# One gather ahead of the accumulation's gate, and a first leftover split by VectorE

## The edit

In each chunk GpSimd issues two gathers instead of one ahead of the accumulation's gate, and one instead of two behind it; the gathers themselves, the gate and the two low passes are the same. In the first chunk alone, the leftover's low part is a VectorE subtraction in place of a negated copy by ACT and the accumulating DMA; VectorE makes the leftover product first, and TensorE multiplies the leftover after both other passes of layer 1. From the second chunk on the counts of the semaphores follow that.

```diff
             def add_leftover(i, k):
-                pool.wait_ge(z5_minus_ready, 2 * i + k + 1)
+                pool.wait_ge(z5_minus_ready, 2 * i + k)
...
             gathers(0)
             gathers(1)
-            add_leftover(0, 0)
             store_group(1)
...
-                gathers(0, 0, 1)
+                gathers(0, 0, 2)
                 add_products(i, 0)
-                gathers(0, 1, 3)
+                gathers(0, 2, 3)
                 low(i, 0, 3)
                 gathers(0, 3, 4)
                 low(i, 0, 5)
...
-                gathers(1, 0, 1)
+                gathers(1, 0, 2)
                 add_products(i, 1)
-                gathers(1, 1, 3)
+                gathers(1, 2, 3)
                 low(i, 1, 3)
                 gathers(1, 3, 4)
                 low(i, 1, 5)
...
# VectorE, products16
+                if exists(i, k, 2):
+                    dve.wait_ge(z5_low_here, 16 * (2 * i + k - 1))
+                elif exists(i, k, 1):
+                    dve.wait_ge(z5_low_first, 1)
                 if exists(i, k, 1):
-                    dve.wait_ge(z5_low_here, 16 * (2 * i + k))
                     dve.wait_ge(z5h_ready, 2 * i + k)
...
+            products16(0, 0)
             products1(0, 0, 0)
-            products16(0, 0)
             products1(0, 0, 1)
+            dve.wait_ge(z5h_ready, 1)
+            dve.tensor_tensor(z5_parts[64:128, :], z5, z5_parts[0:64, :].bitcast(F32),
+                              op=ALU.subtract).then_inc(z5_low_first, 1)
...
# ACT, high16
                 if exists(i, k, 1):
-                    act.wait_ge(mm1_done, 3 * (2 * i + k - 1) + 2)
-                act.activation(z5_parts[64:128, :], z5, ACT.Copy, scale=-1.0).then_inc(z5_minus_ready, 1)
+                    act.wait_ge(mm1_done, 3 if isinstance(i, int) and 2 * i + k == 1 else 3 * (2 * i + k - 1) + 2)
+                    act.activation(z5_parts[64:128, :], z5, ACT.Copy, scale=-1.0).then_inc(z5_minus_ready, 1)
...
# TensorE, apart16 and the first chunk
-                pe.wait_ge(z5_low_here, 16 * (2 * i + k + 1))
+                if exists(i, k, 1):
+                    pe.wait_ge(z5_low_here, 16 * (2 * i + k))
+                else:
+                    pe.wait_ge(z5_low_first, 1)
...
             pair1(0, 0, 0)
-            apart16(0, 0)
             pair1(0, 0, 1)
+            apart16(0, 0, end=True)
             keep_awake(2)
```

More of the change, by code:

```diff
@@ L153, in build @@
         z1_ready, z5_ready, z5h_ready = sem("z1_ready"), sem("z5_ready"), sem("z5h_ready")
-        z5_minus_ready, z5_low_here = sem("z5_minus_ready"), sem("z5_low_here")
+        z5_minus_ready, z5_low_first, z5_low_here = sem("z5_minus_ready"), sem("z5_low_first"), sem("z5_low_here")
         z2_ready, high_ready = sem("z2_ready"), sem("high_ready")
@@ L651, in _, with pair1 @@
         def _(pe):
-            def pair1(i, k, j):
+            def pair1(i, k, j, end=False):
                 if j == 0 and exists(i, k, 1):
@@ L660, in pair1, with apart16 @@
                                          z[:, SLOT1[j], a, half * HALF:(half + 1) * HALF],
-                                         start=(j == 0 and a == 0), stop=(j == 1 and a == 1))
+                                         start=(j == 0 and a == 0), stop=(end and a == 1))
                 last.then_inc(mm1_done, 1)
-            def apart16(i, k):
+            def apart16(i, k, end=False):
                 pe.wait_ge(z5h_ready, 2 * i + k + 1)
-                pe.wait_ge(z5_low_here, 16 * (2 * i + k + 1))
+                if exists(i, k, 1):
+                    pe.wait_ge(z5_low_here, 16 * (2 * i + k))
+                else:
+                    pe.wait_ge(z5_low_first, 1)
                 for half in range(2):
                     last = pe.matmul(ps1[:, half, :], w5_parts[:], z5_parts[:, half * HALF:(half + 1) * HALF],
-                                     start=False, stop=False)
+                                     start=False, stop=end)
                 last.then_inc(mm1_done, 1)
@@ L726, in phase @@
                 if not last:
-                    pair1(i, k + 1, 1)
+                    pair1(i, k + 1, 1, end=True)
                 for p in PE_ORDER[1:-1]:
```

## The computation

```python
e = stack([tbl_f[ids[:, f]] for f in range(32)], axis=1)        # 1024 x 32 x 64
def cin(h, h0, W, b):                                           # W: 128 x (Hn * 32)
    return relu(einsum('bhd,bmd,ohm->bod', h, h0, W.reshape(128, Hn, 32)) + b)
x1 = cin(e, e, W1, b1)
direct2 = cin(x1[:, :64], e, W2, b2)
z = sum(concatenate([x1[:, 64:], direct2], axis=1), axis=-1)
h = relu(concatenate([z, dense_ctx], axis=1) @ W_top1 + b_top1)
h = relu(h @ W_top2 + b_top2)
y = h @ W_top3
```

## Where the time went without the edit

| | |
|---|---|
| median of 3 runs | 2172.46 us (2170.96 to 2172.71) |
| the profiled execution: its own time, its span | 2174.89 us, 2173.2 us |
| busy: PE, DVE, ACT, POOL | 95%, 94%, 78%, 69% |
| TensorE waiting for GpSimd's low pass (PE ps L678 <- POOL z_low L336) | 69.1 us in 63 waits |
| GpSimd's gate waiting for TensorE (POOL gates L316 <- PE ps L678) | 143.6 us in 62 waits |
| chain that ended last: PE, POOL | 60%, 26% |
| a chunk in the chain (two successive low passes ending, 1021.99 and 1054.33) | 32.34 us |

### Its profile

How to read it: one execution, slowest core, us unless ns; L and a number is a source line. 1 busy time by engine, 2 the same in 40 slices (tenths; PEclk the granted TensorE clock), 3 DMA queues, 4 the chain that set the end, 5 groups by cost and what they waited for, 6 DMA issues and landing times.

```text
span 2173.2 us, 27356 instructions
## 1 busy us (share of the span) xinstructions
PE 2056.6 (95%) x6876; PEld 1295.0 (60%) x6876; DVE 2043.7 (94%) x914; ACT 1695.9 (78%) x5007; POOL 1507.8 (69%) x835
## 2 busy tenths in 40 slices
PE   4899999999999999999999999999999999999998
PEld 1465666666666666666666665666666666666654
DVE  2799999999999999999999999999999999999991
ACT  1688788888788788788888887788888888888882
POOL 4577777677777677677777777777767777777330
PEclk9999999999999999999999999999999999999999
DMA  5788787788788788788778788788778778778760
GB/s 175 184 219 204 189 216 204 194 216 207 194 207 209 196 204 222 194 198 217 198 193 224 201 195 205 199 193 227 199 193 219 202 195 221 202 193 215 204 129 0
DMA packets 124160, 426.92 MB, mean 196 GB/s; under 512 B 25601, under 2 KB 25985, under 8 KB 115826
## 3 DMA queue, kind: packets, MB, share of 16 engines
q1 hardware_dynamic: 92562, 322.24, 55.4%
q0 software_dynamic: 31584, 104.51, 22.5%
HBM read 195.97 MB, written 12.60 MB: 96 GB/s over the span
## 4 chain that ended last, share of the span: by engine, by line
PE 60%; POOL 26%; issue 7%; DMA 3%; ACT 2%; DVE 1%; SPq 1%; POOLq 0%; ACTq 0%; DVEq 0%
PE ps L678 49%; POOL z_low L336 13%; PE ps L659 10%; POOL gathered L302 9%; POOL zs L328 2%; POOL gates L316 1%; DMA gathered<-in_table,row_no 1%; ACT ps L550 1%; ACT z_high L585 1%; DVE z L490 1%; PE ps L767 1%; DVE z_low L451 0%; DMA x_arr<-x 0%; SPq L227 0%; DMA rot<-field_rows 0%
## 5 line engine op out<-in xcount | busy, mean ns | idle before, releaser
L585 ACT ACTIVATE z_high<-z 128x2048 fp32r<-128x2048 f32 x320 | 606.6, 1911 | 133.3 <-DVE z L490 131.7
L302 POOL DMA_INDIRECT gathered<-in_table,row_no x256 | 584.5, 2283 | 65.8 <-issue 61.1
L336 POOL TENSOR_TENSOR z_low<-z,z_high 128x2048 fp32r<-128x2048 f32 x128 | 591.1, 4618 | 56.2 <-PE ps L678 36.1
L550 ACT ACTIVATE ps<-ps,b_sb 128x64 f32<-128x64 f32 x2048 | 596.8, 319 | 9.0 <-PE ps L678 8.9
L490 DVE TENSOR_TENSOR z<-x_arr,rot 128x2048 f32<-128x2048 f32 x256 | 580.1, 2287 | 21.8 <-DMA x_arr<-x 19.9
L490 DVE TENSOR_TENSOR z<-x_arr,rot_ps 128x2048 f32<-128x2048 f32 x256 | 573.0, 2278 | 3.0 <-ACT rot_ps L599 1.8
L678 PE MATMUL ps<-z_high,w_high 128*128 128x512 f32 x1280 | 487.0, 461 | 69.1 <-POOL z_low L336 69.1
L451 DVE TENSOR_TENSOR z_low<-z,z_high 128x2048 fp32r<-128x2048 f32 x192 | 476.9, 2484 | 28.9 <-ACT z_high L585 28.9
L550 ACT ACTIVATION_READ_ACCUMULATOR ps<-ps,b_sb 128x1 f32 x2048 | 493.8, 241 | 0.0
L659 PE MATMUL ps<-z,w_sb 128*128 128x512 f32 x1024 | 464.5, 597 | 6.4 <-ACT ps L550 4.4
L678 PE MATMUL ps<-z,w_sb 128*128 128x512 f32 x1024 | 463.0, 595 | 3.7 <-DVE z L490 3.7
(11 more groups left out here) (53 smaller groups left out, 1237.8 us busy)
## 6 DMA issues: line engine op xcount, KB each, us to landing
rot<-field_rows SPq DMA_DIRECT2D x256, 512.0 KB, 6.2
x_arr<-x SPq DMA_DIRECT2D x128, 512.0 KB, 8.0
x_arr<-x SPq DMA_DIRECT2D x256, 256.0 KB, 6.2
zs<-z POOLq DMA_DIRECT2D x64, 1024.0 KB, 12.0
fields<-field_rows SPq DMA_DIRECT2D x63, 512.0 KB, 10.0
leftover<-field_rows SPq DMA_DIRECT2D x64, 256.0 KB, 3.6
z_parts<-leftover POOLq DMA_DIRECT2D x64, 256.0 KB, 3.6
field_rows<-gathered POOLq DMA_DIRECT2D x62, 128.0 KB, 4.4
```

The source lines that it names most:

```text
L302: pool.indirect_dma_start(gathered[:, j * D:(j + 1) * D], None, table, bass.IndirectOffsetOnAxis(ap=row_no[:, part, n:n + 1], axis=0)).the ...
L336: pool.tensor_tensor(z2_low[:, LOW_SLOT[p], :, :], z[:, SLOT2[p], :, :], z2_high[:, HIGH_SLOT[p], :, :].bitcast(F32), op=ALU.subtract).the ...
L550: last = act.activation(ps[rows, half, at:at + D], ps[rows, half, at:at + D], ACT.Relu, bias=bias[rows, :], accum_out=sums[rows, e:e + 1])
L585: act.activation(z2_high[:, HIGH_SLOT[p], :, :], z[:, SLOT2[p], :, :], ACT.Copy).then_inc(high_ready, 1)
```

## Timing with the edit

Change in run time: -1.1%.

The changed kernel takes 2149.58 us (median of 4 runs, 2146.65 to 2152.32), beside 2172.59 us before: a ratio of 0.989, 95% interval 0.9873 to 0.9906. That is 23 us, about half of the 45 us forecast, and the time stands inside the forecast range. The two profiled executions lie further apart than the medians (2174.89 and 2146.65 us), so sums over their traces come out near 28 us.

A forecast was written before the change was run, and what follows sets the result against it. A chain alternating between TensorE and GpSimd was taken to bound each 32.34 us chunk, with VectorE nearly full. From 2172 us, about 36 us over 31 chunk pairs and 10 us at the start gave 2127 us, range 2100 to 2157.

The forecast's parts named there:

- The start: First chunk: without TensorE's 7.27 us wait for the leftover's DMA, ACT's first relu begins near 40 instead of 50.17, another 10 us.
- The steady state: GpSimd's low pass, held until VectorE's PSUM pass starts, comes 1.0 us earlier; 1.0 to 1.4 us per pair, about 36 us.
- What the pair would inherit: Chunks with 0.68 us idle: low pass stays put except for what it inherits; pair gain 1.0 to 1.4 us.
- The chunks with 0.68 us of idle time: Every second chunk: the gate moves some 1.5 us later and the low pass stays put, except for what it inherits.
- The way to a slower kernel: Every second chunk: later gate pushes remaining gather past another VectorE boundary, 2.2 us in 31 chunks, 2230 us; slower, chance 0.04.

## Looking back

### Why the prediction was right in direction and twice too large

**The main cause.** The 23 us come from two places. The changed start, alone, took the kernel from 2170.46 to 2162.77 us; moving the gather brought 13 to 15 us more (2162.77 to 2149.58, or by the ratios 0.9959 and 0.989; the two kernels were timed apart), and only in odd chunks (counting from 0; those whose gate had 2.90 us of idle time), where the distance between GpSimd's low passes fell from 32.33 to 31.71 us. With the gather moved in odd chunks only, the kernel took 2150.52 us, beside 2149.58 with both moves, and the even chunks stayed at 32.31 us, 32.38 with both. The odd chunks stop at 31.71 because ACT's high pass, which makes the tile that GpSimd's low pass reads, then ends last: the low pass starts 0.09 us behind it.

**The start: right.** The forecast was 10 us, from TensorE's 7.27 us wait for the leftover's DMA and the first relu at 50.17 us. The relu moved to 39.12 us; with the start changed alone the second chunk's low pass came 10.2 us earlier, and nothing took that back. The time measured for it, 6 to 11.5 us, holds the 10. Part of it is clock, as the busy time of each engine by stretch shows (columns: stretch, its length, busy us and instructions of PE, PEld, DVE, ACT and POOL, granted clock, DMA share, GB/s), two stretches of before and one of after:
```profile
36.00:43.00 7.00, 0.00 (x0) 0.00 (x0) 2.29 (x1) 0.79 (x1) 3.79 (x7) 0.70 0.90 244
43.00:49.00 6.00, 5.95 (x8) 2.85 (x9) 1.22 (x1) 0.00 (x0) 0.00 (x0) 0.50 0.01 2
```
```profile
31.00:38.00 7.00, 6.52 (x15) 2.96 (x16) 5.75 (x4) 0.00 (x0) 3.97 (x2) 1.00 1.03 397
```
Before, TensorE stood idle for 7 us and then ran the leftover and the second layer-1 pass at 0.50, its lower level (1.2 GHz): that second pass took 6.09 us. After, it follows the first pass without a break at the upper level (2.4 GHz), 7.13 us for both, where the first alone took 3.70 us before. By that, an estimate, 2.7 us of the start's gain (6.09 less 3.43) are that pass's clock. The forecast had not counted them, so that its 10 us came out is in part luck.

**The steady state: the path was right, what ends it was not.** The forecast put 1.0 to 1.4 us on each pair of chunks, 36 us in all; 0.62 us a pair came, and 13 to 16 us in all (the 16 from the two traces, where the lead grows from 12.6 to 28.45 us). The step that failed is that the low pass would be held only until VectorE begins its pass from PSUM, 1.0 us earlier than before. The forecast asked which engines share a boundary with GpSimd, and not when the low pass's own input is ready. In the trace before, ACT's high pass of that tile ended at 1016.60 us and the low pass began at 1017.36: less the 0.09 us that lie between the two at best, the room was 0.67 us, not 1.0, and 0.62 us is what odd chunks gained. In the changed kernel the low pass begins at 997.73, 0.32 us behind VectorE's pass from PSUM (997.41). Putting four of ACT's sums behind that high pass let it begin 0.40 us earlier; the low pass followed by as much, and odd chunks fell to 31.33 us. That is the test of it; the time of that kernel, 2144.39 us (2139.84 to 2148.58), does not stand clear of the changed kernel's, because even chunks rose.

**What the pair would inherit: wrong.** The upper end, 1.4 us, let an odd chunk's saving on VectorE (2.87 to 2.29 us on one pass, which did happen) shorten the next chunk too. Even chunks went from 32.34 to 32.38 us. The saving did reach VectorE: its pass from PSUM in an even chunk came 31.68 us after the one in the odd chunk ahead, 32.33 before (medians). But the low pass there still stands 1.01 us behind that pass, where the odd chunk's has moved up to 0.31. So the odd chunk's lead is kept and nothing is added. GpSimd begins late in even chunks, because it waits for the group's store to land before it can form row numbers and gather (1.73 us in chunk 30 of the changed kernel, 1.50 in the same chunk before). One even chunk of the changed kernel, chunk 46, fits this: its store landed after a wait of 1.02 us, the low pass began 0.08 us behind ACT's high pass, and the chunk took 31.69 us. No run moves the store alone.

**The chunks with 0.68 us of idle time: right.** In these, the even chunks, the gate was forecast to slip some 1.5 us and the low pass to stay. The gate came 2.1 us after the TensorE pass it needs, straight behind the second gather, and the low pass began when the third gather ended. Leaving that third gather out, with nothing else changed in these chunks but the counts, brought them to 31.70 us and the kernel to 2123.13 us; the low pass then began 0.09 us behind ACT's high pass. So the room was there, 0.7 us a chunk, and a gather behind the gate filled it.

**The way to a slower kernel** (the later gate pushing the remaining gather past one more VectorE boundary, 2.2 us a chunk) did not come about: the usual even chunk ended its gather at the same boundary. Only three even chunks took 33.0 us; in these the low pass stood 1.6 us behind VectorE's pass from PSUM, and GpSimd had waited 3.5 to 3.8 us for the store.

**Open.** Some chunks take 33 to 34 us in every trace but that of the kernel with one gather left out, in the kernel before as well. They may be why sums over a whole trace and the medians of several runs differ by a few us. Five odd chunks of the changed kernel (11, 23, 35, 47 and 59, every twelfth) gained nothing, 32.39 to 32.42 us: in them GpSimd stands idle 8.15 us before the leftover's gate, 2.9 us more than in the odd chunks that gained (5.25 us), and the profile names nothing that it waited for. Their cause stays open.

### To carry to other kernels

Before sizing what a shortened queue will bring, list every input of the instruction at its end with the time it is ready: the gain is capped by the second-latest, which the chain of waits does not show because it waits for nothing yet. Work moved ahead of a gate is free only as far as the engine idled there; count the idle time per kind of chunk, not on average (2.90 and 0.68 us here gave 0.62 us and nothing). And when two engines alternate, do not count a chunk's saving twice: the next chunk keeps the lead, and shortens only if its own last input comes sooner too (31.71 us in odd chunks, 32.38 still in even ones).

### What the runs showed of the hardware

A gather on GpSimd took 0.94 us where VectorE was idle (at 22.76 us in the changed kernel), 1.07 us where it read PSUM (below), and 1.8 to 2.95 us beside VectorE's passes with both inputs in SBUF: there it ended about 1 us after the next VectorE pass began. In an even chunk of the changed kernel the gather that began at 1027.46 ended at 1030.11, VectorE having begun its next pass, one from PSUM, at 1029.08. The kernel with four of ACT's sums put behind its high pass has the same gather beside such a pass from its start:
```profile
1029.34 1.07 POOL L302 DMA_INDIRECT gathered<-in_table,row_no  x1 [0.30 <-issue]
```
The accumulating DMAs that GpSimd issues do not stretch so: 0.9 to 1.05 us each from chunk to chunk. This one of the kernel before lies wholly beside a VectorE pass with both inputs in SBUF (1035.54 to 1037.83 us):
```profile
1035.63 0.90 POOL L322 DMA_DIRECT2D z_parts<-leftover  x1
```
VectorE in turn is held by GpSimd's low pass. In the kernel with the sums put behind, GpSimd's second low pass ended at 1044.19 us (1039.57 and 4.62), and a VectorE product from SBUF that began at 1041.51 lasted 4.82 us instead of 2.29:
```profile
1041.51 4.82 DVE L444 TENSOR_TENSOR z<-fields,rot 128x2048 f32<-128x2048 f32 x1
```
It ended 2.1 us after the low pass, about one undisturbed pass.

The Trainium skill ("SBUF — State Buffer", section "Who interferes with whom") states that a VectorE instruction with two inputs in SBUF contends with a GpSimd instruction that reads SBUF, and that the one which comes later is blocked until the other is through. The rows here agree for products and low passes, 4.82 us beside 2.29. That a gather, whose row numbers lie in SBUF, is stretched beside such passes while an accumulating DMA is not, the rows above show; that it is the same lock, no run here tests.
